# A 64-expert mixture computed on 111 blocks of 128 gathered tokens instead of all experts on all tokens

### Which function is being tuned?

```python
probs = softmax(x @ gate_w.T)                  # 64 experts
weights, chosen = top_k(probs, 6)              # then divided by their sum
y = sum(weights[k] * (silu(x @ w1[chosen[k]].T) @ w2[chosen[k]].T) for k in range(6))
                                               # experts are 176 wide: w1 is 64 x 176 x 256, w2 is 64 x 256 x 176
gate, up = split(x @ shared_gate_up.T)         # each 352 wide
x_out = x_in + y + (silu(gate) * up) @ shared_down.T
```

### Which lines change?

A token's row is computed only for the experts that it chose. A table made on chip gives each pair of token and expert a slot in one of 111 blocks of 128 slots; a block belongs to one expert, and slots are left empty where an expert's count is no multiple of 128. For each block, GpSimd gathers 128 rows of the normalized tokens from HBM with an indirect DMA, SyncE loads w1 and w2 of the block's expert by its number and stores the result; products are float32, unsplit. At the end 48 indirect DMAs bring the results back by token, and VectorE adds them with their weights. The shared expert is computed on the tokens in order. w1 is copied once from HBM to HBM into rows by expert: 36 DMAs, issued at the start of ScalarE's stream in the sparse feed-forward stage of layer 0. Lines of the diff that make the routing, the shared expert and most of the slot table are left out.

```diff
@@ -1394,6 +1394,8 @@
 
             @block.scalar
             def _(act):
+                m.issue_repack(act)
+
...
+class Grouped:
+
+
+    EXPERTS, WIDTH, CHOSEN, SHARED = 64, 176, 6, 3
+    HALF = WIDTH // 2
+    BLOCKS = TOKENS * CHOSEN // P + EXPERTS - 1
+    W_SLOTS, X_SLOTS, Y_SLOTS, R_SLOTS = 6, 6, 6, 14
+
+
+def repack_grouped(nc, m, dram):
+
+    of = Grouped
+    period = 8
+    tiles = period * of.WIDTH // P
+    m.w1_rows = nc.dram_tensor("w1_rows", (of.EXPERTS, P, DC * of.WIDTH), F32, kind="Internal").ap()
+    m.repacked = nc.alloc_semaphore(name="repacked")
+    to = m.w1_rows.rearrange("(g e) p (c u) -> e c g p u", e=period, c=DC)
+    given = dram["w"].rearrange("(g t) p n -> t g p n", t=tiles)
+    pieces = []
+    for e in range(period):
+        unit = e * of.WIDTH
+        while unit < (e + 1) * of.WIDTH:
+            stop = min((e + 1) * of.WIDTH, (unit // P + 1) * P)
+            pieces.append((e, unit - e * of.WIDTH, unit // P, unit % P, stop - unit))
+            unit = stop
+
+    def issue(act):
+        for e, first, tile, at, count in pieces:
+            for c in range(DC):
+                act.dma_start(to[e, c, :, :, first:first + count],
+                              given[tile, :, :, c * P + at:c * P + at + count]).then_inc(m.repacked, 16)
+
+    m.repack_count = len(pieces) * DC * 16
+    return issue
+
+
+def grouped_mixture(nc, m, dram, name):
+    of = Grouped
+    experts, chosen, blocks, half = of.EXPERTS, of.CHOSEN, of.BLOCKS, of.HALF
+    x_rows = nc.dram_tensor(name + "_x_rows", (TOKENS, D), F32, kind="Internal").ap()
+    y_rows = nc.dram_tensor(name + "_y_rows", (blocks * P, D), F32, kind="Internal").ap()
+    w2_rows = dram["w"].rearrange("t p n -> (t p) n").rearrange("(e c k) n -> e k c n", c=2, k=half)
+    pairs = TOKENS // (2 * P)
+    shared_units = pairs * of.SHARED
...
+                sp.wait_ge(norm.xn_done, TT)
+                sp.dma_start(x_rows.rearrange("(t p) d -> p t d", p=P), m.x_n[:]).then_inc(x_stored, 16)
+                sp.wait_ge(m.repacked, m.repack_count)
+                sp.wait_ge(owner_kept, 1)
+
+                def store(b):
+                    sp.wait_ge(y_kept, b + 1)
+                    sp.dma_start(y_rows[b * P:(b + 1) * P, :], y[:, b % of.Y_SLOTS, :]).then_inc(y_stored[b % of.Y_SLOTS], 16)
+
+                for b in range(blocks):
+                    slot = b % of.W_SLOTS
+                    e = sp.value_load(owner_row[0:1, b:b + 1], min_val=0, max_val=experts - 1)
+                    wait_for(sp, y_ready, b - of.W_SLOTS + 1)
+                    sp.dma_start(w1[:, slot, :, :], m.w1_rows[bass.ds(e, 1)].rearrange("e p (c u) -> p (e c) u", c=DC)
+                                 ).then_inc(w_loaded[slot], 16)
+                    sp.dma_start(w2[:, slot, :, :], w2_rows[bass.ds(e, 1)].rearrange("e k c n -> k (e c) n")[:, :, D:2 * D]
+                                 ).then_inc(w_loaded[slot], 16)
+                    if b >= of.W_SLOTS:
+                        store(b - of.W_SLOTS)
+                for b in range(blocks - of.W_SLOTS, blocks):
+                    store(b)
+
...
+                def turn(b):
+                    pe.wait_ge(gathered[b % of.X_SLOTS], 16 * (b // of.X_SLOTS + 1))
+                    wait_for(pe, x_kept, b - 1)
+                    for c in range(DC):
+                        last = pe.transpose(turn_bank[b % 2][:, c * P:(c + 1) * P], x_rows_of[:, b % of.X_SLOTS, c * P:(c + 1) * P],
+                                            m.ident[:])
+                    last.then_inc(x_turned, 1)
+
+                def up(b):
+                    slot = b % of.W_SLOTS
+                    pe.wait_ge(w_loaded[slot], 32 * (b // of.W_SLOTS + 1))
+                    pe.wait_ge(x_kept, b + 1)
+                    wait_for(pe, h_kept, b - 1)
+                    for n in range(2):
+                        for c in range(DC):
+                            last = pe.matmul(pair_bank[b % 2][0:half, n * P:(n + 1) * P], w1[:, slot, c, n * half:(n + 1) * half],
+                                             x_t[:, b % 2, c * P:(c + 1) * P], start=(c == 0), stop=(c == DC - 1))
+                    last.then_inc(h_ready, 1)
+
+                def down(b):
+                    pe.wait_ge(h_kept, b + 1)
+                    wait_for(pe, y_kept, b - 1)
+                    for n in range(2):
+                        last = pe.matmul(y_bank[b % 2][:, 0:D], h[:, b % 2, n * P:(n + 1) * P], w2[:, b % of.W_SLOTS, n, :],
+                                         start=(n == 0), stop=(n == 1))
+                    last.then_inc(y_ready, 1)
+
...
+                norm.tensor(pe, use=logits)
...
+                for n in range(TT * chosen):
+                    pe.wait_ge(one_hots, n + 1)
+                    last = pe.matmul(place_bank[:, 0:blocks], in_block[:, n, :], of_block[:, n, :],
+                                     start=(n == 0), stop=(n == TT * chosen - 1))
+                last.then_inc(table_ready, 1)
+                shared_in(3)
+                shared_out(2)
+                shared_out(3)
+                wait_for(pe, pair_kept, shared_units)
+                wait_for(pe, shared_y_kept, TT)
+                turn(0)
+                turn(1)
+                up(0)
+                for b in range(blocks):
+                    if b + 2 < blocks:
+                        turn(b + 2)
+                    if b + 1 < blocks:
+                        up(b + 1)
+                    down(b)
+
...
+                for b in range(blocks + 1):
+                    if b < blocks:
+                        act.wait_ge(h_ready, b + 1)
+                        wait_for(act, y_ready, b - 1)
+                        act.activation(h[:, b % 2, :], pair_bank[b % 2][0:half, 0:2 * P], ACT.Silu).then_inc(h_kept, 1)
+                    if b > 0:
+                        n = b - 1
+                        act.wait_ge(y_ready, n + 1)
+                        if n >= of.Y_SLOTS:
+                            act.wait_ge(y_stored[n % of.Y_SLOTS], 16 * (n // of.Y_SLOTS))
+                        act.copy(y[:, n % of.Y_SLOTS, :], y_bank[n % 2][:, 0:D]).then_inc(y_kept, 1)
+
...
+                pool.wait_ge(x_stored, 16)
+                pool.wait_ge(table_kept, 1)
+                for b in range(blocks):
+                    wait_for(pool, x_turned, b - of.X_SLOTS + 1)
+                    pool.indirect_dma_start(x_rows_of[:, b % of.X_SLOTS, :], None, x_rows,
+                                            bass.IndirectOffsetOnAxis(table[:, b:b + 1], 0)).then_inc(gathered[b % of.X_SLOTS], 16)
+                for n in range(of.Y_SLOTS):
+                    pool.wait_ge(y_stored[n], 16 * len(range(n, blocks, of.Y_SLOTS)))
+                for n in range(TT * chosen):
+                    k, t = n // TT, n % TT
+                    wait_for(pool, added, n - of.R_SLOTS + 1 + TT if n >= of.R_SLOTS else 0)
+                    pool.indirect_dma_start(y_of[:, n % of.R_SLOTS, :], None, y_rows,
+                                            bass.IndirectOffsetOnAxis(slot_i[:, t, k:k + 1], 0)).then_inc(returned[n % of.R_SLOTS], 16)
+
...
+                for n in range(TT * chosen):
+                    t, k = n // chosen, n % chosen
+                    of_slot = t * 8 + k
+                    dve.tensor_scalar(in_block[:, n, :], row[:], part[:, 0, of_slot:of_slot + 1], None, ALU.is_equal)
+                    dve.tensor_scalar(of_block[:, n, :], row[:, 0:blocks], part[:, 1, of_slot:of_slot + 1], column[:, t:t + 1],
+                                      ALU.is_equal, ALU.mult).then_inc(one_hots, 1)
+                    if n == 0:
+                        dve.wait_ge(owner_turned, 1)
+                        dve.tensor_copy(owner_row[:], logit_bank[0:1, 0:P]).then_inc(owner_kept, 1)
+                dve.wait_ge(table_ready, 1)
+                dve.tensor_copy(table[:], place_bank[:, 0:blocks]).then_inc(table_kept, 1)
...
+                for b in range(blocks):
+                    dve.wait_ge(x_turned, b + 1)
+                    wait_for(dve, h_ready, b - 1)
+                    dve.tensor_copy(x_t[:, b % 2, :], turn_bank[b % 2][:, 0:D]).then_inc(x_kept, 1)
+                    if b >= 3:
+                        weigh(b - 3)
+                    t = b - 3 - 3 * chosen
+                    if 0 <= t < TT:
+                        dve.wait_ge(shared_y_kept, t + 1)
+                        dve.tensor_tensor(m.x[:, t, :], m.x[:, t, :], shared_y[:, t, :], ALU.add).then_inc(added, 1)
+                dve.wait_ge(weighed, 3 * chosen)
+                for n in range(TT * chosen):
+                    k, t = n // TT, n % TT
+                    dve.wait_ge(returned[n % of.R_SLOTS], 16 * (n // of.R_SLOTS + 1))
+                    dve.wait_ge(added, n + 1)
+                    dve.scalar_tensor_tensor(m.x[:, t, :], y_of[:, n % of.R_SLOTS, :], weight[:, t, k:k + 1], m.x[:, t, :],
+                                             ALU.mult, ALU.add).then_inc(added, 1)
 
```

(274 more changed lines are left out.)

### What did one profiled run look like?

One profiled execution on the slowest core, in us unless ns is written; L12 is line 12 of the kernel. 1 busy time (PEld: TensorE's weight loads), 2 busy tenths in 40 slices (PEclk: granted clock), 3 DMA queues, 4 the chain that ended last, 5 costly groups with the idle time before them and its releaser, 6 DMA issues. The chain is left out here.

```text
span 2641.3 us, 44144 instructions
## 1 busy us (share of the span) xinstructions
PE 2380.8 (90%) x12870; PEld 1925.0 (73%) x12870; DVE 1791.6 (68%) x4552; ACT 1380.9 (52%) x3117; POOL 653.0 (25%) x942
## 2 busy tenths in 40 slices
PE   6799977698999977799998799999998999997999
PEld 4455556487989954599997677777776799996887
DVE  6677758666878853778887455555555788886665
ACT  4688822465666630466664344444443666663333
POOL 4333212202333301233331122122211233331221
PEclk9799988899999977799998899999999999997999
DMA  1000020102111110100000344444442000002431
GB/s 56 11 0 0 1 80 0 60 3 83 66 66 66 60 51 1 29 19 22 19 12 25 102 126 126 131 131 126 124 131 68 19 18 18 18 12 62 122 113 58
DMA packets 81221, 147.61 MB, mean 56 GB/s; under 512 B 12260, under 2 KB 47236, under 8 KB 78440
## 3 DMA queue, kind: packets, MB, share of 16 engines
q1 hardware_dynamic: 80712, 143.33, 18.5%
q10 hardware_dynamic: 416, 3.15, 0.3%
HBM read 144.86 MB, written 1.57 MB: 55 GB/s over the span
## 5 line engine op out<-in xcount | busy, mean ns | idle before, releaser
L2065 ACT ACTIVATE l2f_gate<-bank 128x512 f32<-128x512 f32 x182 | 108.8, 598 | 311.3 <-PE bank L2005 311.3
L2108 DVE TENSOR_TENSOR l2f_h<-l2f_gate,l2f_mix 128x512 f32<-128x512 f32 x176 | 121.8, 692 | 218.9 <-ACT l2f_gate L2065 218.9
L1885 POOL TENSOR_TENSOR l2f_low<-l2f_raw,l2f_high 128x512 fp32r<-128x512 f32 (+1 forms) x91 | 120.2, 1321 | 461.4 <-ACT l2f_high L1880 461.4
L2113 DVE TENSOR_TENSOR l2f_h_low<-l2f_h,l2f_h_high 128x512 fp32r<-128x512 f32 x182 | 177.9, 1015 | 28.9 <-ACT l2f_h_high L2073 28.7
L2033 PE MATMUL bank<-l2f_h_high,l2f_high 128*128 128x512 f32 x364 | 151.7, 417 | 35.4 <-DVE l2f_h_low L2113 35.4
L2003 PE MATMUL bank<-l2g_x_high,l2f_high 128*128 128x512 f32 x376 | 147.6, 392 | 4.7 <-PEq L1740 4.7
L2004 PE MATMUL bank<-l2g_x_low,l2f_high 128*128 128x512 f32 x376 | 147.2, 392 | 0.0
L2005 PE MATMUL bank<-l2g_x_high,l2f_low 128*128 128x512 f32 x376 | 147.2, 391 | 0.0
L634 ACT ACTIVATE l1a_prob<-l1a_masked,l1a_shift,l1a_q_scale 128x512 f32<-128x512 f32 x128 | 104.4, 816 | 79.9 <-DVE l1a_shift L688 78.8
L2035 PE MATMUL bank<-l2f_h_low,l2f_high 128*128 128x512 f32 x364 | 142.5, 391 | 0.0
L2037 PE MATMUL bank<-l2f_h_high,l2f_low 128*128 128x512 f32 x364 | 142.0, 390 | 0.0
(11 more groups left out here) (519 smaller groups left out, 7686.9 us busy)
## 6 DMA issues: line engine op xcount, KB each, us to landing
l2f_raw<-in_l2f_w SPq DMA_DIRECT2D x88, 256.0 KB, 3.9
l2f_mix<-shares SPq DMA_DIRECT2D x80, 256.0 KB, 3.9
l1a_side<-rms SPq DMA_DIRECT2D x16, 1024.0 KB, 4.9
l2f_mix<-shares SPq DMA_DIRECT2D x16, 448.0 KB, 3.9
l2f_mix<-shares SPq DMA_DIRECT2D x16, 384.0 KB, 3.6
l3f_raw<-in_l3f_w SPq DMA_DIRECT2D x24, 256.0 KB, 3.8
l3f_mix<-shares SPq DMA_DIRECT2D x16, 384.0 KB, 3.8
l2f_mix<-shares SPq DMA_DIRECT2D x16, 320.0 KB, 3.6
```

The costliest lines, as they stand in the source:

```text
L1885: pool.tensor_tensor(self.low[:, slot, at], self.raw[:, slot, at], self.high[:, slot, at].bitcast(F32), ALU.subtract).then_inc(self.low_do ...
L2108: dve.tensor_tensor(h[:, n, :], gate[:, n, :], mix[:, slot, columns], ALU.mult).then_inc(h_done, 1)
L2113: dve.tensor_tensor(h_low[:, slot % 2, columns], h[:, n, :], h_high[:, slot % 2, columns].bitcast(F32), ALU.subtract).then_inc(low_done, 1)
```

### What were the times without the change?

| | us |
|---|---|
| median of 3 runs (lowest, highest) | 2642.3 (2640.61, 2644.06) |
| the profiled execution, its own time | 2643.14 |
| its span in the profile | 2641.3 |
| TensorE busy in the span | 2380.8 (90%) |
| TensorE weight load, VectorE busy | 1925.0 (73%), 1791.6 (68%) |
| ScalarE, GpSimd busy | 1380.9 (52%), 653.0 (25%) |
| mean busy share of the DMA engines, 1600 to 2050 us | 0.43, at 118 GB/s |

### Did it help?

Change in run time: -3.9%.

| | before | after |
|---|---|---|
| median of 4 runs (lowest, highest), us | 2643.18 (2640.61, 2644.9) | 2540.26 (2534.55, 2545.14) |
| ratio | | 0.9611, 95% interval 0.9588 to 0.9633 |
| profiled execution, its own time and span | 2643.14, 2641.3 | 2538.97, 2537.1 |
| sparse stage of layer 0, from its first VectorE row to that of the next stage | 132.9 | 234.0 |
| stages between | 947.8 | 948.3 |

The kernel is 103 us faster: the mixture gives 205 us, and the sparse stage of layer 0, far ahead of it, takes 101 us back. Nothing else moved by more than 1.5 us.

A forecast was written before the change was run, and what follows sets the result against it. TensorE was taken to bound the mixture, 605 us, to be replaced by 407 us, a gain of 198 us; the w1 copy costs 136 us. 2642 - 198 + 136 = 2580 us, range 2430 to 2770 us.

The forecast's parts named there:

- The mixture was put at 407 us: Mixture after the change: routing and shared expert, blocks and gathers back together 407 us, down from 605, a gain of 198 us.
- 75 us for routing, slot table and shared expert: Mixture: normalizing and routing stay, and with the slot table and the shared expert take 75 us.
- 265 us for the blocks: Mixture: 111 blocks at 2.4 us each take 265 us in all.
- 67 us for the gathers back: End of the mixture: 48 gathers back at an estimated 1.4 us each, 67 us.
- A block was put at 2.4 us: Each block: about 620 KB moved in 2.1 us at 293 GB/s; with SyncE's and GpSimd's work, 2.4 us.
- an allowance for SyncE and GpSimd: Each block: SyncE's register loads and three issues, and an unpriced GpSimd gather, bring the time taken to 2.4 us.
- The term of TensorE: Each block: two transposes (0.14 us each), four products of 128 columns (0.16), two of 256 (0.24), 1.4 us on TensorE.
- The copy of w1 was to hold ScalarE: Sparse stage: ScalarE stands in its 36 issues for nearly the whole copy; the stage slips by about 136 us.
- The size of the copy: w1 copy: 11.5 MB in some 36,900 short runs, 39 us by bytes or 224 us by packets; taken as 140 us.
- the way to a slower kernel: Short runs spread badly over DMA engines, holding ScalarE 300 us; blocks cost 3 us; about 2810 us. Chance of slower: 0.35.

### Why was the prediction right, and which of its terms were off?

The change makes the kernel 103 us faster (ratio 0.961). The main cause is that the mixture, in which TensorE was busy for 413 of 450 us (1600 to 2050 us) with 24 split matmuls for each of 88 tiles of hidden units over all tokens, became 111 blocks of 2.36 us: 605 us became 401 us. About half of that gain is given back, because ScalarE stands for 105 us in the 36 issues of the copy of w1 at the start of an earlier stage that needs ScalarE.

- The mixture was put at 407 us after the change: 75 us for routing, slot table and shared expert, 265 us for the blocks, 67 us for the gathers back. The trace has 68, 267 and 65 us, 401 in all. This part held to 2%. The 75 us and the 1.4 us a gather in the 67 us rested on no row, so their closeness is partly luck; a gather back came every 1.25 us.
- A block was put at 2.4 us: 2.1 us of transfers, 1.4 us of TensorE beneath them, and an allowance for SyncE and GpSimd. It takes 2.36 us. That TensorE does not set this was tested: with half of the down product left out the kernel took 2541.9 us, no change. What does set it is not fully told apart. SyncE's own instructions take 2.19 us a block, it hardly waits for another engine (5.9 of 248 us), and in 68 of 104 blocks the next store was issued 2.15 to 2.25 us after the last. In the others an issue held it longer, the transfers moved 263 GB/s on average (622.6 KB a block) where 293 GB/s were forecast, and the late gathers' packets took 308 ns instead of 147. With the w1 loads left out a block takes 2.08 us and the kernel 29.5 us less, but this takes away bytes and one of SyncE's three issues. So the allowance for SyncE stood for a real limit; that its size was right was luck, as no row gave one. What a shorter sequence on SyncE alone would give, no run shows.
- The term of TensorE was mis-sized: "1.4 us by busy time over count" is 1.96 us, the pace of the early blocks with the w1 loads left out, where TensorE is busy for 100 of 100 us. The count of a float32 row was taken as the number of products. It is twice that: 444 up products leave 888 records. Priced by products the same rows give 2.5 us, above the 1.96 us, so they were not a price for this stage either way. Only because SyncE and the transfers took longer did this not show in the sum. Had they been cut as well, as a further change might, the forecast would have been off by 0.56 us a block.
- The copy of w1 was to hold ScalarE for nearly its whole length, since a full queue holds its issuer. The hold is there: the issues take 104.9 us and the stage grows by 101 us. With the same 36 issues on SyncE, which has nothing else to do in that stage, the kernel took 2443.7 us, 97 us less, and the stage ended when it did before the change. So it is the hold, and not the copy's traffic. That a queue has to drain is argued from the hold's length: it follows the copy, and shrinks to 60.8 us when the same runs move faster.
- The size of the copy was set too high, 140 us. It lay between two bounds, 39 us by bytes and 224 us by packets at 97 ns each. A short run takes 25 ns of an engine, a quarter of the 97 ns; but only about half of the DMA engines worked at the copy (share 0.54), so two errors partly made up for each other. With the rows of each DMA outside instead of its 8 groups of experts, 745 runs start in a us instead of 392, the hold is 60.8 us, and the kernel takes 2495.9 us. The spread over the engines, named in the prediction as the way to a slower kernel, was there, with a hold of a third of the 300 us feared.

The forecast of 2580 us missed by 40 us, of which 35 us are the copy (136 us against 101 us) and the rest the mixture's 6 or 7 us.

### What carries over to other kernels?

A DMA issue is not free for the engine that makes it: 36 issues of short runs held theirs for 105 us, so long copies belong in the stream of an engine that has nothing to do in that stage (here 97 us of 2540). Before a matmul is priced by busy time over count, the count must be set against the number of products that the program makes. Where two limits have nearly the same busy share, cut each one alone and then both: the one whose cut alone does nothing is not the limit. A load that is cut takes its issue along, so the issuing engine's own sequence has to be read before the bytes are blamed (here 2.19 of the 2.36 us a block). Blocks sized for the worst case are paid for whether tokens fill them or not: 111 ran, where the reference's routing of its inputs fills 76.

### What did the runs show of the hardware?

The same short copy from HBM to HBM, 36,864 runs of 313 bytes on average, held its issuer for 104.9 us with the dimension of 8 outside and for 60.8 us with the dimension of 128 outside, at 24 to 26 ns of an engine for each run in both. A run of 313 bytes was thus far cheaper than the mean packet of the kernel before, 97 ns for 1.8 KB, though dearer by the byte (0.08 against 0.05 ns).

An indirect DMA of 128 rows of 1 KB occupies GpSimd for 0.95 us, with 0.30 us to the next one where nothing holds it, whether it brings tokens to the blocks or results back: 48 of them in a row set the pace of the 65 us at the end of the mixture.

A load of one number into a SyncE register took 0.46 us (median of 111), and three DMA issues 0.33 to 0.35 us each when nothing held them; with the moves between them a block cost SyncE 2.19 us.
